# Adjacent moving columns in a sort and a degree count, and two weights of a graph layer multiplied once

### What does this kernel compute?

```python
deg = segment_sum(ew_sl, row_sl)            # per source node, with self-loops of weight 1
dinv = where(deg > 0, rsqrt(deg), 0.0)
norm = dinv[row_sl] * ew_sl * dinv[col_sl]
xw = h6_all @ W
h7 = segment_sum(xw[col_sl] * norm[:, None], row_sl) + b
h = relu(h7 @ W1 + b1)
out = h @ W2 + b2
```

### Which lines change?

Sort and degrees: the one-hot factors and the values lie so that the moving columns of one product are adjacent in memory (before, neighbours were 13 or 16 elements apart). So that VectorE still reads pairs of adjacent elements, one-hot factors and inputs are held twice where they are broadcast. The degrees' inputs are copied by ScalarE in the first phase, stored to memory, and fetched again while the first experts are chosen; the number of tile columns goes from 49 to 50. Buffers of the count are carved out of the aggregate's. Second graph layer: W and W1 are multiplied on the chip once, and the bias b times W1 is added to b1; each tile then has two products with weights instead of three, and one pair of evictions by ScalarE fewer.

```diff
 # the sort: factors, products, eviction
-        self.hi = c.sb(ctx, name + "_hi", [P, HALVES, RANK_COLS], BF16)
-        self.high_of = c.sb(ctx, name + "_high_of", [P, HIGH, BATCH], BF16)
+        self.hi = c.sb(ctx, name + "_hi", [P, HALVES, RANK_COLS, TWICE], BF16)
+        self.high_of = c.sb(ctx, name + "_high_of", [P, HIGH, TWICE], BF16)
...
-        self.pick_hi = c.sb(ctx, name + "_pick_hi", [P, HIGH, BATCH], BF16)
+        self.pick_hi = c.sb(ctx, name + "_pick_hi", [P, BATCH, HIGH, TWICE], BF16)
...
-        self.moved = moved[:].rearrange("p (b f q c) -> p b f q c", b=4, f=PIECES, c=BATCH)
+        self.moved = moved[:].rearrange("p (b c q f) -> p b c q f", b=4, c=BATCH, f=PIECES)
...
-        nc.vector.scalar_tensor_tensor(self.hi[:], bits[:, 0], float(RUN), bits[:, 1], ALU.mult, ALU.add).then_inc(self.split, 1)
+        for i in range(TWICE):
+            last = nc.vector.scalar_tensor_tensor(self.hi[:, :, :, i], bits[:, 0], float(RUN), bits[:, 1], ALU.mult, ALU.add)
+        last.then_inc(self.split, 1)
...
-        nc.vector.tensor_tensor(self.pick_hi[:], self.high_of[:],
-                                self.hi[:, h, cols].unsqueeze(1).broadcast_to([P, HIGH, BATCH]), ALU.is_equal).then_inc(self.hi_picked, 1)
+        nc.vector.tensor_tensor(self.pick_hi[:], self.high_of[:].unsqueeze(1).broadcast_to([P, BATCH, HIGH, TWICE]),
+                                self.hi[:, h, cols].unsqueeze(2).broadcast_to([P, BATCH, HIGH, TWICE]), ALU.is_equal).then_inc(self.hi_picked, 1)
...
-        nc.vector.tensor_tensor(self.moved[:, b], self.pick_hi[:].unsqueeze(1).broadcast_to([P, PIECES, HIGH, BATCH]),
-                                self.pieces[:, 0:PIECES, j:j + BATCH].unsqueeze(2).broadcast_to([P, PIECES, HIGH, BATCH]),
+        many = [P, BATCH, HIGH, PIECES // TWICE, TWICE]
+        nc.vector.tensor_tensor(self.moved[:, b].rearrange("p c q (g i) -> p c q g i", i=TWICE),
+                                self.pick_hi[:].unsqueeze(3).broadcast_to(many),
+                                self.pieces[:, j:j + BATCH].rearrange("p c (g i) -> p c g i", i=TWICE).unsqueeze(2).broadcast_to(many),
                                 ALU.mult).then_inc(self.moved_done, 1)
...
-            last = nc.tensor.matmul(self.py[:, 0:SIDE], self.pick_lo[:, v, j], self.moved[:, b, :, :, j].rearrange("p f q -> p (f q)"),
+            last = nc.tensor.matmul(self.py[:, 0:SIDE], self.pick_lo[:, v, j], self.moved[:, b, j].rearrange("p q f -> p (q f)"),
 # the degrees: inputs copied in the first phase, and the loop
+            nc.scalar.activation(deg[:, DEG_TILE:DEG_NODE].rearrange("p (c i) -> p c i", i=TWICE),
+                                 self.tiles[1].unsqueeze(2).broadcast_to([P, COLS, TWICE]), ACT.Copy)
+            nc.scalar.activation(deg[:, DEG_NODE:DEG_WEIGHT], pieces[:, :, SRC_NODE], ACT.Copy)
+            nc.scalar.activation(deg[:, DEG_WEIGHT:].rearrange("p (c f i) -> p c f i", f=3, i=TWICE),
+                                 pieces[:, :, WEIGHT:WEIGHT + 3].unsqueeze(3).broadcast_to([P, COLS, 3, TWICE]), ACT.Copy).then_inc(doubled, 1)
+            act.wait_ge(doubled, 1)
+            act.dma_start(self.deg_in, deg).then_inc(deg_stored, 16)
+            act.wait_ge(deg_stored, 16)
...
+                nc.vector.tensor_tensor(self.tile[:, u].rearrange("p c (t i) -> p c t i", i=TWICE),
+                                        self.tile_of[:].rearrange("p (t i) -> p t i", i=TWICE).unsqueeze(1).broadcast_to([P, UNROLL, pairs_of, TWICE]),
+                                        src_tile[:, j].unsqueeze(2).broadcast_to([P, UNROLL, pairs_of, TWICE]), ALU.is_equal).then_inc(made, 1)
...
+                nc.vector.tensor_tensor(self.weighted[:, u].rearrange("p c f (t i) -> p c f t i", i=TWICE),
+                                        self.tile[:, u].rearrange("p c (t i) -> p c t i", i=TWICE).unsqueeze(2).broadcast_to(many),
+                                        weights[:, j].unsqueeze(3).broadcast_to(many), ALU.mult).then_inc(weighted, 1)
...
-                    last = nc.tensor.matmul(self.pd[:, 0:3 * TILES], self.node[:, u, :, j],
-                                            self.weighted[:, u, :, :, j].rearrange("p f t -> p (f t)"),
+                    last = nc.tensor.matmul(self.pd[:, 0:3 * BUCKETS], self.node[:, u, :, j],
+                                            self.weighted[:, u, j].rearrange("p f t -> p (f t)"),
 # the second graph layer, TensorE
+            for n in range(KD):
                 for m in range(KD):
-                    for k in range(KD):
-                        last = nc.tensor.matmul(p[v % 2][:, m], w_[:, k, m * P:(m + 1) * P], x_[:, v, k],
...
+                    last = nc.tensor.transpose(pw[n][:, m], w[:, n, m * P:(m + 1) * P], ident[:])
+            last.then_inc(w_turned, 1)
+            pe.wait_ge(w_copied, 1)
+            for m in range(KD):
+                for k in range(KD):
+                    nc.tensor.matmul(po[0][:, D + m:D + m + 1], w1[:, k, m * P:(m + 1) * P], b[:, k:k + 1], start=k == 0, stop=k == KD - 1)
+            for n in range(KD):
+                for k in range(KD):
+                    last = nc.tensor.matmul(po[n][:, 0:D], w_t[:, k, n * P:(n + 1) * P], w1[:, k], start=k == 0, stop=k == KD - 1)
+            last.then_inc(w_product, 1)
...
-                        pe.wait_ge(h7_done, t - 1)
-                    product(pa, w, z, v).then_inc(first, 1)
+                        pe.wait_ge(relued, t - 1)
+                    for m in range(KD):
+                        for k in range(KD):
+                            last = nc.tensor.matmul(pb[v % 2][:, m], w_both[:, k, m * P:(m + 1) * P], z[:, v, k],
+                                                    start=k == 0, stop=k == KD - 1)
+                    last.then_inc(second, 1)
...
-                    pe.wait_ge(h7_done, t + 1)
-                    if old(t, 2):
-                        pe.wait_ge(relued, t - 1)
-                    product(pb, w1, h7, v).then_inc(second, 1)
```

More of the change, by code:

```diff
@@ L49 @@
 HIGH = UNITS * RUN
-DST_TILE, DST_NODE, SRC_NODE, WEIGHT, SRC_TILE = 0, 1, 2, 3, 6
+DST_TILE, DST_NODE, SRC_NODE, WEIGHT = 0, 1, 2, 3
+TWICE = 2
+DEG_TILE, DEG_NODE, DEG_WEIGHT, DEG_LEN = 0, 2 * COLS, 3 * COLS, 9 * COLS
 PIECES = 6
@@ L497, in second_graph @@
         st = c.sb(ctx, name + "_st", [P, TILES, 6], FP32)
-        pa = [c.ps(ctx, f"{name}_pa{u}", [P, KD, P]) for u in range(2)]
+        w_t = c.sb(ctx, name + "_w_t", [P, KD, D], FP32)
+        w_both = c.sb(ctx, name + "_w_both", [P, KD, D], FP32)
+        b_both = c.sb(ctx, name + "_b_both", [P, KD], FP32)
+        pw = [c.ps(ctx, f"{name}_pw{u}", [P, KD, P]) for u in range(KD)]
         pb = [c.ps(ctx, f"{name}_pb{u}", [P, KD, P]) for u in range(2)]
@@ L503, in second_graph @@
         stored = [c.sem(f"{name}_stored{u}") for u in range(SLOT)]
+        w_turned = c.sem(name + "_w_turned")
+        w_copied = c.sem(name + "_w_copied")
+        w_product = c.sem(name + "_w_product")
+        w_merged = c.sem(name + "_w_merged")
         turned = c.sem(name + "_turned")
         scaled = c.sem(name + "_scaled")
-        first = c.sem(name + "_first")
-        h7_done = c.sem(name + "_h7_done")
         second = c.sem(name + "_second")
@@ L524, in body @@
                     sp.dma_start(x[:, v], tile_rows(x_in, t)).then_inc(loaded[v], 16)
-                if now := at(5):
+                if now := at(4):
                     t, v, i = now
@@ L534, in _ @@
         def _(dve):
+            dve.wait_ge(w_turned, 1)
+            for n in range(KD):
+                last = nc.vector.tensor_copy(w_t[:, :, n * P:(n + 1) * P], pw[n][:])
+            last.then_inc(w_copied, 1)
+            dve.wait_ge(w_product, 1)
+            nc.vector.tensor_tensor(b_both[:], b1[:], po[0][:, D:D + KD], ALU.add)
+            for n in range(KD):
+                last = nc.vector.tensor_copy(w_both[:, n], po[n][:, 0:D])
+            last.then_inc(w_merged, 1)
             def body(at):
@@ L539, in body @@
                     if old(t, SLOT):
-                        dve.wait_ge(first, t - (SLOT - 1))
+                        dve.wait_ge(second, t - (SLOT - 1))
                     n = bass.ds(t * P, P)
@@ L543, in body @@
                                             ALU.mult).then_inc(scaled, 1)
-                if now := at(3):
+                if now := at(2):
                     t, v, i = now
@@ L549, in body @@
                     nc.vector.tensor_tensor(xb[:, v], x[:, v], b2_row[:], ALU.add).then_inc(biased, 1)
-                if now := at(4):
+                if now := at(3):
                     t, v, i = now
@@ L569, in _ @@
         def _(act):
+            act.wait_ge(w_merged, 1)
+            act.sem_inc(passed, 1)
             def body(at):
                 if now := at(1):
[L572 to L579, removed]
                     t, v, i = now
@@ L584, in body @@
                     for m in range(KD):
```

(59 more changed lines are left out.)

76 lines of the change are left out of this document (42 added, 34 removed).

### What did one profiled run look like?

One profiled execution on the slowest core, in us unless ns is written; L12 is line 12 of the kernel. 1 busy time (PEld: TensorE's weight loads), 2 busy tenths in 40 slices (PEclk: granted clock), 3 DMA queues, 4 the chain that ended last, 5 costly groups with the idle time before them and its releaser, 6 DMA issues. The chain is left out here.

```text
span 4885.1 us, 77203 instructions
## 1 busy us (share of the span) xinstructions
PE 3700.9 (76%) x19075; PEld 2654.5 (54%) x19076; DVE 2316.8 (47%) x5236; ACT 875.1 (18%) x2565; POOL 2302.0 (47%) x2251
## 2 busy tenths in 40 slices
PE   5488888989888885999980366666666899919992
PEld 5344444444444473569980244444444689919991
DVE  6666666676666365653334344444444341111112
ACT  0122222222222130013320000000000234403330
POOL 0366666666666456720007577777777200030004
PEclk9688888888888975569995677777777799959996
DMA  2655554443433165312226433333333421151114
GB/s 96 206 146 149 130 135 125 129 114 107 114 105 108 61 171 169 113 29 70 70 83 205 141 106 106 106 106 105 106 106 106 84 79 47 48 178 36 37 37 163
DMA packets 527338, 528.94 MB, mean 108 GB/s; under 512 B 204985, under 2 KB 450410, under 8 KB 526634
## 3 DMA queue, kind: packets, MB, share of 16 engines
q0 software_dynamic: 102880, 262.88, 18.9%
q1 hardware_dynamic: 253712, 137.04, 10.6%
q10 hardware_dynamic: 170554, 126.83, 8.6%
HBM read 404.45 MB, written 122.00 MB: 108 GB/s over the span
## 5 line engine op out<-in xcount | busy, mean ns | idle before, releaser
L1537 POOL DMA_INDIRECT e_rows<-xn,e_rec x832 | 921.1, 1107 | 637.4 <-DMA e_rec<-rec 425.5
L1618 PE MATMUL e_pa<-e_rows,e_pick 128*128 x1928 | 718.9, 528 | 568.5 <-DVE e_pick L1562 553.2
L1537 POOL DMA_INDIRECT e_rows<-y,e_rec x868 | 823.1, 948 | 310.2 <-issue 228.3
L1618 PEld LDWEIGHTS e_pa<-e_rows,e_pick 128*128 128x128 f32 x1928 | 463.7, 260 | 823.4 <-issue 751.5
L1618 PE MATMUL e_pa<-e_msg,e_pick 128*128 128x256 f32 x1856 | 614.0, 460 | 180.1 <-DVE e_msg L1558 179.5
L1618 PEld LDWEIGHTS e_pa<-e_msg,e_pick 128*128 128x128 f32 x1856 | 364.3, 218 | 401.9 <-DVE e_msg L1558 202.4
L1562 DVE TENSOR_SCALAR e_pick<-node_ids,e_rec 128x128 f32 x964 | 295.5, 374 | 486.1 <-SPq L1493 261.1
L2121 PE MATMUL x_po<-w,x_ht 128*128 x1744 | 402.9, 379 | 0.0
L1558 DVE TENSOR_TENSOR e_msg<-e_rows,e_pe 128x512 f32<-128x512 f32 x464 | 316.4, 682 | 159.3 <-PE e_pe L1607 157.8
L1607 PE MATMUL e_pe<-w_edge,e_attr 64*128 64x256 f32 x1856 | 371.7, 482 | 2.1 <-DVE so_moved L891 2.1
L1310 ACT ACTIVATE so_pick_lo<-iota,so_minus_lo 128x128 bf16<-128x128 f32 x832 | 249.8, 387 | 687.5 <-PE so_py L1325 484.0
(11 more groups left out here) (279 smaller groups left out, 5082.8 us busy)
## 6 DMA issues: line engine op xcount, KB each, us to landing
e_attr<-in_attr_pairs ACTq DMA_DIRECT2D x464, 64.0 KB
x_x<-xs SPq DMA_DIRECT2D x162, 128.0 KB
ys<-x_y ACTq DMA_DIRECT2D x162, 128.0 KB
e_rows<-y,e_rec POOLq DMA_INDIRECT x868, 2.8
xs<-zeros ACTq DMA_DIRECT2D x32, 424.0 KB
so_ids<-ids_src ACTq DMA_DIRECT2D x64, 208.0 KB
e_rows<-xn,e_rec POOLq DMA_INDIRECT x832
g_x<-x SPq DMA_DIRECT2D x98, 128.0 KB
```

The costliest lines, as they stand in the source:

```text
L1537: pool.indirect_dma_start(out=rows[:, u, k], out_offset=None, in_=table, in_offset=bass.IndirectOffsetOnAxis(ap=rb[:, u, k, row_word:row_w ...
L1618: last = nc.tensor.matmul(pa[u % 2][:, 0:D], pick[:, u % 2, k], moving, start=k == 0, stop=k == PAIR - 1)
```

### What were the times without the change?

| | |
|---|---|
| profiled execution, its own time | 4886.98 us |
| its span | 4885.1 us, 77203 instructions |
| mean granted TensorE clock | 0.813 |
| TensorE products, busy | 3700.9 us (76%) |
| VectorE, busy | 2316.8 us (47%) |
| GpSimd, busy | 2302.0 us (47%) |
| ScalarE, busy | 875.1 us (18%) |
| 900 to 1200 us (first aggregation with the sort), busy of 300 us | TensorE 259.45, VectorE 204.94, GpSimd 195.95, ScalarE 76.52; granted clock 0.85 |
| 1950 to 2150 us (degrees), busy of 200 us | TensorE 196.55, VectorE 133.91, GpSimd 95.26; granted clock 0.50 |
| 1920 to 2145 us, GpSimd's scatter of rows beside the degrees | 117.8 us busy, 38.5 us idle |
| 3880 to 3900 us (second graph layer) | granted clock 1.00 |
| second graph layer, second product of one tile and of the next (timeline) | begin at 3899.78 and 3902.65 us |

### Faster or slower?

Faster: a run takes 3.8% less time than it did.

The kernel after takes 4701.18 us, the median of three runs (4699.98 to 4702.79), against 4887.02 us before: a ratio of 0.9621, 95% interval 0.9599 to 0.9643. The time is inside the predicted range, 11 us above the predicted 4690 us. Its parts are not what was predicted.

| stage | before | after | measured | predicted |
|---|---|---|---|---|
| head, to the first edge product | 196.7 us | 201.5 us | +4.8 | +5 |
| first aggregation with the sort, to the start of the last write of the sorted edges | 1412.0 us | 1203.1 us | -208.9 | -110 |
| from there to the first dispatch | 305.2 us | 305.6 us | +0.4 | 0 |
| first dispatch, beside the degrees | 237.6 us | 292.7 us | +55.1 | -57 |
| first experts, merge and second aggregation | 1688.9 us | 1689.4 us | +0.5 | 0 |

What follows compares the result with a forecast made beforehand. TensorE was taken to bound the first aggregation and the second graph layer, VectorE the degrees after the change; 4887 - 110 - 57 - 43 + 5 + 5 = 4687 us, predicted as 4690 us, range 4620 to 4785.

Steps and rivals of the forecast that it cites:

- the head: Head: doubled inputs, their trip through memory and VectorE's strided writes cost some 5 us more.
- The place and the reason for the sort's gain: First aggregation: TensorE is the fullest engine; strided reading, at 1.87 ns a column independent of the clock, slows the sort's products.
- The way to the other side: Sort and degrees: VectorE's products half as fast, strided reading not the cause; about 4955 us, chance of slower 0.04.
- The size of the sort's gain: First aggregation: 832 products shed 168 ns each, about 140 us of TensorE; 110 us taken, as GpSimd's own work is about 1130.
- The degrees: First dispatch: VectorE becomes the bound, about 170 us instead of 227, 57 us saved; GpSimd's scatter still fits under that.
- The second graph layer: TensorE never idle there; a tile of 2.87 us loses 0.88 us, 43 us less, with 5 us back for the weights' product.

### Why was the prediction right in its total and wrong in two of its terms?

**The main cause.** The kernel became faster because TensorE reads the moving columns of the sort's 832 products from adjacent addresses. Of the 186 us, the first aggregation gave 209 and the second graph layer 40; the dispatch of rows to the first experts took 55 back and the head (all that comes ahead of the aggregation) 5, other stages 2. Before the change it took 4887.02 us and after it 4701.18 us; with the sort alone put back as before, it took 4898.94 us. With nothing changed but the order in which TensorE reads (neighbours 12 bytes apart, all vector work as in the changed kernel) it took 4835.13 us, 134 us more than the changed kernel. Going from 26-byte steps to adjacent columns, a burst of 13 products went from 4.11 us by way of 3.08 us (12 bytes) to 1.11 us; 64 bursts are 192 and 126 us, and the time moved by 198 and 134 us. The strided burst took as long at a granted clock of 0.68 as at 1.00 (4.12 and 4.11 us), the adjacent one 1.98 us at 0.50 and 1.11 us at 1.00.

**The place and the reason for the sort's gain: right.** It was argued that 1.87 ns a column at two different clocks points to the strided reading, and that TensorE, the fullest engine, sets the pace of the aggregation. The two runs with the sort's reading put back, in whole or in part, say so. The way to the other side, VectorE's products at half the speed with inner runs of two, did not come: the sort's product took 1296 ns instead of 1383, the degrees' weighted product 1398 instead of 1375. The Trainium skill, page SBUF - State Buffer, section on Door 1, states that SBUF is read in lines of 16 bytes and that each access that crosses to a new line pays a penalty. By that rule each step of 26 or 32 bytes is to a new line, and three steps of four at 12 bytes. The trace agrees: a column costs 1.88 and 1.86 ns at 26 and 32 bytes, and 1.41 ns at 12, which is 0.75 times 1.88. With adjacent columns one step in eight is to a new line, but a column costs 0.51 ns at a granted clock of 1.00 and 0.91 ns at 0.50, not an eighth of 1.88: there something that goes with the clock sets the pace.

**The size of the sort's gain: wrong, twice in the same direction.** First, the adjacent product was expected to be held at 148 ns by its weight load; that was the load's duration in the degrees, at half the clock. The one whole burst of the sort that ran at half the clock took 152 ns a product, but nearly all others ran at a granted clock of 1.00 and took 85 ns, so the sort shed 192 us and not 140. Nor is it the load's duration that binds: in the changed degrees a load lasts 166 ns, and a product holds TensorE 139 ns (115.5 us for 832). Second, only 110 us of it were let through, on the ground that GpSimd's own work of about 1130 us sets a floor. The floor was right and was far below the stage: after the change GpSimd is busy 903 us and issuing 232 in a stage of 1204 us (to the end of the last write; 1413 us before). All of the 192 us came through. A little more came with it: the granted clock in the stage rose from 0.86 to 0.90, and the edge products of the same number hold TensorE 52 us less (614.0 + 371.7 against 579.9 + 353.9). Not more than some 17 us were gained from that (209 less 192). GpSimd, with 94% of the stage taken, is now the engine with the least room; that it sets the stage's pace now was not tried. A cut for what other engines may not let through has to come from a floor that is reached; between 1413 and 1130 us there was room for all of it.

**The degrees: the step that failed.** It was said that VectorE would become the bound, with the degrees done in about 170 us, and that GpSimd's scatter, 118 us busy and 38 idle, would still fit under that. The first half is right: VectorE has no idle time and the degrees take 155 us. The second half is wrong: the scatter's time is not its own. Before, VectorE waited 68.5 us for TensorE, some 1.4 us in each round, and no scatter took more than 2.1 us. Those waits were counted as waste to be removed, and the scatters' short times hung on them. Without them the first scatter lasted 144.25 us, until 0.85 us after VectorE's last operation, and 97 scatters came afterwards: 293 us instead of 238 for the stage, and 57 us of gain became 55 us of loss. Four kernels show it. With the degrees' old products put back the stage is 237.5 us and the kernel 4646.35 us. With a wait for TensorE added to VectorE in each round the kernel took 4620.83 us, and with a shorter one, in which VectorE only waits for its own last operation (9.9 us in all), 4593.38 us, 108 us faster than the changed kernel. With the old products, but half of them left out so that VectorE has no pause either, a scatter was held 146.9 us in the profiled run; so it is not the new form of the vector operations that does it.

The Trainium skill, page SBUF - State Buffer, section Who interferes with whom, states that VectorE and GpSimd share one pair of ports under an exclusive lock and that a VectorE operation with two inputs in SBUF contends with a GpSimd instruction that reads SBUF. All three products of the degrees have two inputs in SBUF, and the trace agrees, with 144.25 us for one scatter. The trace shows one thing beside it: the scatter got in at none of the 145 boundaries between VectorE's operations that passed while it was held. Where VectorE pauses once in each round, about half of the scatters do get in at a boundary without a pause (49 of 98 with the wait for TensorE, 46 of 93 with the wait for itself). No kernel here changed where VectorE's inputs lie, so that two inputs in SBUF are what it takes is not shown.

**The second graph layer: right.** It was expected to save 43 us and give back 5 for the weights' product. A tile takes 1.98 us instead of 2.88 (43 us over 48 tiles), the product of the weights puts some 7 us ahead of the first tile, the pipeline over the tiles is one step shorter, and the stage is 39.6 us shorter. Before the change TensorE was never idle there (busy 138.0 of 138.0 us from 3842 to 3980 us), so what it no longer does is gained whole. No kernel had this part of the change alone; its share is read from the stage's times.

**The total: right by two errors that cancel.** For the aggregation, the dispatch, the second layer and the head the predicted terms were -110, -57, -38 and +5 us, the measured ones -209, +55, -40 and +5. The range held the time, but as evidence for the reasoning the total is worth little.

**What stays open.** When VectorE works without a pause, the scatter isn't always held: with half of the old products, three runs took about 4700 us and three about 4577 us, and in the kernel before the first scatter passed in VectorE's second round, ahead of its first pause. With the new vector operations all three traces without an added wait show it held, and all 13 runs of these kernels agree with that in their times. What decides between the two, and how one pause in a round helps a scatter that then passes at a boundary without one, was not tried.

### What carries over to other kernels?

Let TensorE read adjacent moving columns, and pay for it on VectorE by holding operands twice if need be: a 168-column bf16 product went from 316 to 85 ns, and with TensorE the fullest engine all of it showed in the time. Before you remove an engine's waits, ask who works in them: where VectorE's operations read two SBUF operands beside indirect DMAs of GpSimd, an unbroken row of them can hold GpSimd for as long as it lasts. One short wait per round, here 9.9 us in all, gave back 108 us. Before you carry an operation's duration from one stage to another, look at the granted clock of both: 148 ns at half the clock stood where 85 ns were measured at the full one.

### What did the runs show that was not expected?

- A column of a moving bf16 operand cost 1.88 ns at steps of 26 bytes, at a granted clock of 1.00 as at 0.68, 1.86 ns at 32 bytes at 0.50, and 1.41 ns at 12 bytes. Adjacent it cost 0.51 ns at 1.00 and 0.91 ns at 0.50.
- One indirect DMA of GpSimd lasted 144.25 us beside back-to-back VectorE products and 0.96 us when VectorE was idle. Beside VectorE's products a scatter, held or not, ended 0.82 to 0.85 us after the end of one of them.
- A pause of VectorE of 0.15 to 0.24 us per round of some 3.2 us sufficed: two scatters passed in most rounds, one of them at a boundary without a pause, and the stage ended 12 us after the degrees.
- One kernel, with the degrees' old vector operations and half of their products, so that VectorE made no pause, took either about 4577 or about 4700 us.
- An added wait in VectorE made the kernel faster twice, by 80 and by 108 us.
